# Turning the expert weights inside the attention bodies, and 40 instead of 16 early expert tiles

## The chip, the cores and the metric

The kernel runs on one core of a Trainium2 chip. The metric is the device time of one execution in microseconds (us). A difference of about 1% is what a measurement of this kernel can tell from no change.

## The reference

The input x holds 8 sequences of 512 tokens with 128 features, 4096 tokens in all. Two blocks follow one another, each inside `x = x + layernorm(block(layernorm(x)))`.

```python
# attention block (16 heads of 8), per sequence
xn = rms_norm(x, ln1_w); q, k, v = xn @ Wq, xn @ Wk, xn @ Wv   # q and k normalized per head
attn = softmax(where(causal, (q @ k.T + rel_bias[bucket]) * scale, -1e6))
y = (attn @ v) @ Wo + x
out = relu(rms_norm(y, ln2_w) @ W1) @ W2 + y                   # hidden 512
# mixture of experts (8 experts, inner size 352, two per token)
top_w, top_idx = top_k(softmax(x @ router_w.T), 2)
y = sum over the 2 chosen experts e of top_w * ((silu(x @ gate_e.T) * (x @ up_e.T)) @ down_e.T)
```

## The kernel before

**Bodies and slots.** The program is written out as ten bodies of 20 slots each, b = 0 to 9 and n = 0 to 19. Bodies 0 to 7 are attention bodies: in slot n of body b, TensorE makes the scores of one unit of heads of sequence b (L548 `scores`), ScalarE takes their exponentials (L801), VectorE or GpSimd multiplies them with the bias table (L1089, L357, L364, L365), and TensorE multiplies them with the values (L576). Around these, each body also prepares the queries and keys of a later sequence, carries sequence b-1 through the rest of its block (L614 `on_m1` on TensorE, L1091 `post`, `stats` and the lines L1298 to L1311 on VectorE), and routes sequence b-2: logits, `top2` (L1135), counts, `place` (L1152) which works out where each token goes, and `scatter` (GpSimd, L1400), 8 indirect DMAs that write the tokens into per-expert regions of `slots`. Bodies 8 and 9 have no attention units; they finish sequences 6 and 7.

**What sets the order.** Every engine runs its own list in order. The tables `PE_AT`, `ACT_AT`, `DVE_AT` and `POOL_AT` (L44 to L51) give the slot in which each engine does each step; the first dict holds for bodies 0 to 7, the second for 8 and 9. A step waits for its inputs on semaphores, and everything behind it on its engine waits too. SyncE's queue issues all ordinary DMAs, in order.

**The expert weights.** Gate, up and down weights arrive by three large DMAs (L452 to L455) after the last scores, since they land where keys, queries and bias table were. TensorE turns them in 68 transposes of 128x128, 17 lots of four blocks (L663 `weights`), two lots per slot from slot 4 of body 8 (`WEIGHTS_AT`). They go through the scores' PSUM, and ScalarE and VectorE copy the lots out in turn (L343 `copy_lot`) to `WALL`.

**The expert tiles.** There are 72 tiles of 128 token slots. One tile (the four functions named `step`) is a transpose of its tokens (L686), 6 gate and up products (L695), `silu` on ScalarE (L866), a product on VectorE (L1212 `hidden`), 3 down products (L705), and one evacuation (`evac_y`, L872); VectorE also copies the expert's weights (`select`, L1219, its copy is L1221), SyncE loads the tokens (L458 `load`, a ring of 8 buffers), and GpSimd writes the result by an indirect DMA (`put`, L1415), after which the buffer is free. Which expert a tile belongs to is read from a table in SBUF, made in two parts: `expert_tiles` and `slot_table` (L1176, L1191) make the first from the sequences placed so far, the second from all. The first 16 tiles (`EARLY`) are written out, one per slot, from slot 15 of body 8 (`EARLY_AT`) to slot 10 of body 9; in slot 11 the second table is made; the 56 others run in a loop of 8 tiles a round and a last round written out. Then the results are read back, normalized, added and stored.

Of the kernel before, what the change touches and what calls it, by code (L numbers as in the profile page):

```python
# [43 lines left out]
PE_AT = (dict(val=0, turn0=6, turn1=10, xt=-5, qk0=-4, qk1=-2, rx=1, logits=3, vsum=2, o0=4, o1=5, yt=6, wo=7, zt=8, h0=9, h1=10, h2=11, h3=12, ffn_a=13, ffn=13, count=16, peel00=8, peel01=9, peel10=11, peel11=12),  # L44
    dict(rx=0, logits=2, vsum=2, count=3, o0=5, o1=5, yt=6, wo=7, zt=8, h0=9, h1=10, h2=11, h3=12, ffn_a=12, ffn=15))
ACT_AT = (dict(val=3, seed=0, xt=-5, qk0=-4, qk1=-3, out0=15, out1=2, rx=1, rexp=16, yt=6, ysq=13, zt=8, h0=9, h1=10, h2=11, h3=12, xb2=5, part0=6, half0=8, last0=9, part1=10, half1=11, last1=12),
    dict(out1=3, rx=0, xb2=1, rexp=3, yt=6, zt=8, ysq=10, h0=9, h1=10, h2=11, h3=12))
DVE_AT = (dict(norm0=-2, norm1=0, norm2=1, xa=6, xar=-10, lg=1, top2=8, vsum=0, o0=2, o1=4, wo=6, ffn=12, ln=16, place=17, xb=18),
    dict(lg=2, top2=2, vsum=2, place=3, tab0=11, tab1=11, o0=4, o1=5, xa=6, wo=7, ffn=16, ln=18, xb=19))
# [20 lines left out]
def block_kernel(nc, x_d, ln1_d, wq_d, wk_d, wv_d, rel_d, scale_d, wo_d, ln2_d, w1_d, w2_d,  # L70
# [26 lines left out]
    with ExitStack() as ctx:  # L97
# [9 lines left out]
        arena = sb("arena", [P, 8192 + 6144 + 4096 + 2048 + 5120])  # L107
# [32 lines left out]
        XAR = sb("XAR", [P, T, D])  # L140
# [1360 lines left out]
```

## Time and profile before

| | us |
|---|---|
| median of 3 runs | 712.5 (709.31 to 716.69) |
| the profiled execution's own time | 714.42 |
| its span, from the first to the last instruction | 712.7 |
| TensorE busy in the span | 526.7 (74%) |
| VectorE busy | 474.4 (67%) |
| ScalarE busy | 373.3 (52%) |
| GpSimd busy | 341.0 (48%) |
| mean granted TensorE clock | 0.883 of full |

The profile gives each instruction's start and length on its engine (PE is TensorE, DVE VectorE, ACT ScalarE, POOL GpSimd, SP SyncE; "PEld" is TensorE's weight load), the idle time just before it and what ended that idle time. "<-remote" is a wait whose end the trace can't put down to an instruction of this core. Line numbers are those of the kernel.

### The profile page before, as it was taken

The page shows a single profiled execution, that of the slowest core. Times are in us where ns is not written, and L with a number is a line of the kernel's source. Part 1 is how long each engine was busy: PE and PEld are TensorE (multiplying, and loading weights), DVE is VectorE, ACT ScalarE, POOL GpSimd, SP SyncE. Part 2 cuts the span into 40 slices and gives each one's busy share as a digit, 9 for nine tenths or more (in the row PEclk, how much of TensorE's full clock was granted, in tenths as well). Part 3 has the DMA queues.
Part 4 walks back from the last instruction along what each step waited for, and adds up shares of the span by engine and source line. Part 5 has one row for each costly group of instructions (what it writes and reads, how often), then busy time and mean ns, then how long its engine had stood idle before and what let it go on. Part 6 is the DMA issues. An engine that isn't in the chain of part 4 may idle for free.

```text
span 712.7 us, 13915 instructions
## 1 busy us (share of the span) xinstructions
PE 526.7 (74%) x4396; PEld 378.8 (53%) x4397; DVE 474.4 (67%) x1407; ACT 373.3 (52%) x810; POOL 341.0 (48%) x363
## 2 busy tenths in 40 slices
PE   1437589799689798698796895577864999999600
PEld 1213245555455455355454552447754999999600
DVE  6616966689997998996976766545624555555371
ACT  1345576767567666567475662143521454555343
POOL 3022433543584673754745855512451444444374
PEclk9999899999899899779789895769976999999855
DMA  6883220312303312213204106201121222122192
GB/s 163 98 178 104 90 90 23 113 44 75 108 24 99 95 42 89 83 38 93 86 31 140 43 6 192 100 13 39 50 76 30 60 59 64 56 67 59 30 264 74
DMA packets 50936, 56.81 MB, mean 80 GB/s; under 512 B 7580, under 2 KB 44847, under 8 KB 48448
## 3 DMA queue, kind: packets, MB, share of 16 engines
q1 hardware_dynamic: 46528, 47.64, 24.6%
q0 software_dynamic: 4352, 8.47, 3.5%
q8 instruction: 30, 0.49, 0.3%
q14 instruction: 26, 0.21, 0.1%
HBM read 38.24 MB, written 18.37 MB: 79 GB/s over the span
## 4 chain that ended last, share of the span: by engine, by line
PE 42%; DVE 36%; POOL 5%; DMA 4%; issue 4%; ACT 3%; another core or an unknown queue 2%; SPq 1%; DVEq 0%; POOLq 0%; ACTq 0%
PE SC L695 13%; PE OA L705 6%; PE OA L576 5%; PE M L645 3%; DVE QK L1076 3%; PE M L610 3%; DVE STP L1124 2%; DVE arena L1089 2%; PE SC L558 2%; DVE XA L1024 2%; DVE arena L364 2%; DMA parts<-PP 2%; DVE arena L357 1%; DVE PSEL L1166 1%
## 5 line engine op out<-in xcount | busy, mean ns | idle before, releaser
L801 ACT ACTIVATE arena<-SC 128x1024 f32<-128x1024 f32 x160 | 162.7, 1028 | 87.6 <-PE SC L558 56.7
L576 PE MATMUL OA<-arena 128*32 128x256 f32 (+1 forms) x1536 | 102.6, 392 | 32.8 <-issue 30.7
L1418 POOL DMA_INDIRECT ytok<-YS,XG x72 | 70.8, 984 | 94.7 <-ACT YS L875 87.0
L695 PE MATMUL SC<-XART,arena 128*128 128x128 f32 (+1 forms) x864 | 112.2, 282 | 5.3 <-DVE arena L1221 5.3
L695 PEld LDWEIGHTS SC<-XART,arena 128*128 128x128 f32 (+1 forms) x864 | 104.3, 189 | 6.2 <-DVE arena L1221 6.2
L1215 DVE TENSOR_TENSOR QK<-PF,SC 128x256 f32<-128x256 f32 (+1 forms) x144 | 44.2, 348 | 69.1 <-ACT PF L869 61.4
L576 PEld LDWEIGHTS OA<-arena 128*32 128x32 f32 x1536 | 43.4, 119 | 78.7 <-issue 60.3
L1412 POOL DMA_INDIRECT slots<-XB,IDX x64 | 69.2, 1081 | 29.7 <-issue 21.3
L357 POOL TENSOR_TENSOR arena<-arena 128x512 f32<-128x512 f32 x32 | 46.6, 1455 | 73.5 <-ACT arena L801 73.5
L869 ACT ACTIVATE PF<-SC 128x256 f32<-128x256 f32 (+1 forms) x144 | 39.2, 324 | 76.3 <-issue 45.9
L705 PE MATMUL OA<-arena,QK 128*128 (+1 forms) x432 | 62.6, 283 | 8.2 <-ACT YS L875 7.1
L705 PEld LDWEIGHTS OA<-arena,QK 128*128 128x128 f32 (+1 forms) x432 | 56.2, 198 | 9.0 <-issue 9.0
L558 PE MATMUL SC<-arena 72*128 72x512 bf16 x128 | 45.7, 450 | 14.4 <-DMA arena<-parts 13.7
L1221 DVE COPY arena<-arena 128x704 f32 x72 | 38.3, 531 | 20.1 <-issue 17.9
L364 POOL TENSOR_TENSOR arena<-arena 128x512 f32<-128x512 f32 x32 | 41.6, 1299 | 17.1 <-ACT arena L801 16.9
L1089 DVE TENSOR_TENSOR arena<-arena 128x1024 f32<-128x1024 f32 x32 | 40.6, 1269 | 2.0 <-ACT arena L801 2.0
L1397 POOL TENSOR_SCALAR RZ<-MVP 128x4 f32<-128x4 f32 x16 | 11.7, 729 | 56.8 <-DVE MVP L1127 56.8
L1391 POOL TENSOR_TENSOR arena<-arena,CF 128x512 f32<-128x512 f32 x16 | 18.8, 1195 | 39.0 <-ACT CF L897 39.0
L562 PE MATMUL SC<-arena 72*128 72x384 bf16 x128 | 36.2, 336 | 0.3 <-ACT arena L801 0.3
L645 PE MATMUL M<-ZT,W 128*128 128x512 f32 x64 | 35.5, 637 | 0.3 <-ACT H1T L859 0.3
L875 ACT ACTIVATE YS<-OA,XG 128x128 f32<-128x128 f32 x72 | 26.5, 368 | 17.5 <-PE OA L705 5.1
L364 DVE TENSOR_TENSOR arena<-arena 128x512 f32<-128x512 f32 x32 | 24.0, 750 | 14.4 <-ACT arena L801 14.3
(204 smaller groups left out, 1055.4 us busy)
## 6 DMA issues: line engine op xcount, KB each, us to landing
arena<-parts SPq DMA_DIRECT2D x96, 192.0 KB
parts<-PP SPq DMA_DIRECT2D x16, 384.0 KB, 2.5
XG<-slots SPq DMA_DIRECT2D x72, 65.0 KB
arena<-ytok SPq DMA_DIRECT2D x16, 256.0 KB, 5.0
X<-in_L_attn_x SPq DMA_DIRECT2D x4, 512.0 KB, 4.9
arena<-toe SPq DMA_DIRECT2D x8, 256.0 KB, 11.1
out<-X SPq DMA_DIRECT2D x8, 256.0 KB, 2.3
arena<-in_L_ffn_down_w SPq DMA_DIRECT2D x1, 1408.0 KB, 6.3
```

Source lines behind the costliest of these rows:

```text
L357: return eng.tensor_tensor(v, v, tab, ALU.mult)
L364: return [eng.tensor_tensor(a, a, TAB[:, h0:h0 + 3:2, P:3 * P], ALU.mult), eng.tensor_tensor(z, z, TAB[:, h0:h0 + 3:2, P:2 * P], ALU.mult)]
L558: mm = pe.matmul(s[:, 512 * i:512 * i + 512], KS[0:ROWS, h, 0:P], QS[0:ROWS, h, :], start=True, stop=True)
L576: mm = pe.matmul(OA[32 * j:32 * j + 32, g // 2, q0:q0 + n], vals[:, t, 32 * h:32 * h + 32], probs(j), start=first, stop=last, skip_group_c ...
L645: mm = pe.matmul(M1[:, :], W1[:, P * c:P * (c + 1)], ZT[:, :], start=True, stop=True)
L695: mm = pe.matmul(SC[0:n, r % 2, 512 * m + P * c:512 * m + P * (c + 1)], WSEL[r % 2][:, I * m + i0:I * m + i0 + n], XGT[r % 2], start=True, ...
L705: mm = pe.matmul(OA[:, 0, 0:P], HTB[r % 2][0:n, P * c:P * (c + 1)], WALL[0:n, bass.ds(off + 2 * I + P * c, P)], start=c == 0, stop=c == NI ...
L801: act.activation(EB[u], SC[:, n % 2, :], ACT.Exp).then_inc(exp_done, 1)
L1089: dve.tensor_tensor(e, e, TAB[:, heads, P:3 * P], ALU.mult).then_inc(mul_dve, 1)
L1215: ins = dve.tensor_tensor(HTB[r % 2][0:k, c0:c1], SGB[r % 2][0:k, c0:c1], SC[0:k, r % 2, 512 + c0:512 + c1], ALU.mult)
L1412: pool.indirect_dma_start(out=slots_d.ap(), out_offset=bass.IndirectOffsetOnAxis(ap=IDX[r][:, k, t:t + 1], axis=0), in_=XB[r][:, t, k, :], ...
L1418: pool.indirect_dma_start(out=ytok_d.ap(), out_offset=bass.IndirectOffsetOnAxis(ap=XG[r][:, D + 1:D + 2].bitcast(I32), axis=0), in_=YS[r], ...
```

## The change

The weights are turned in 20 lots instead of 17, one lot per slot: seven lots (the blocks of experts 5 to 7) from slot 14 of body 6, the other 13 in slots 3 to 15 of body 7. They are staged in seven 512-wide buffers taken from the rings of the expert tiles and one new tensor, go through the PSUM bank `M0`, and ScalarE alone copies them out, neighbouring pieces joined. `WALL` moves to a part of SBUF that no longer overlaps keys, queries or table. The first table is made in slots 14 and 16 of body 7, from the six sequences placed by then, and 40 tiles are written out, one per slot from slot 0 of body 8. SyncE's zero padding rows go between the loads of tiles 34 and 35. For the table to be ready, `place` moves from slot 17 to 8 in the attention bodies and GpSimd's scatters from slots 18 to 26 (26 is slot 6 of the next body) to 7 to 14; several other entries of the tables move.

```diff
-DVE_AT = (dict(norm0=-2, norm1=0, norm2=1, xa=6, xar=-10, lg=1, top2=8, vsum=0, o0=2, o1=4, wo=6, ffn=12, ln=16, place=17, xb=18),
+DVE_AT = (dict(norm0=-2, norm1=0, norm2=1, xa=6, xar=-11, lg=0, top2=1, vsum=2, o0=4, o1=5, wo=6, ffn=13, ln=16, place=8, xb=18, tab0=14, tab1=16),
-POOL_AT = (dict(far=6, yroot=12, aroot=13, xroot=13, sc0=18, sc1=21, sc2=25, sc3=26),
+POOL_AT = (dict(far=6, yroot=12, aroot=14, xroot=17, sc0=7, sc1=11, sc2=11, sc3=14),
-WEIGHTS_AT = 4
-EARLY = 16
-EARLY_AT = 15
+WEIGHTS_AT = (14, 3)
+EARLY = 40
+PADS_AT = 35
...
-        for j, (dst, src) in enumerate(todo):
-            ins = copy(dst, src)
-        ins.then_inc(wt_free[i % 2], 1)
+        for k, c0, n, at in todo:
+            ins = copy(WALL[0:k, at:at + n], M0[0:k, c0:c0 + n])
+        ins.then_inc(wt_free, 1)
...
     def lots_at(b, n):
-        i = 2 * (n - WEIGHTS_AT)
-        return [(k, lots[k]) for k in (i, i + 1) if b == NB and 0 <= k < NWT]
+        u = NU * b + n
+        first, second = NU * (NB - 2) + WEIGHTS_AT[0], NU * (NB - 1) + WEIGHTS_AT[1]
+        i = u - first if u < first + NHI else u - second + NHI if u >= second else -1
+        return [i] if 0 <= i < NWT else []
     def early_tile(b, n):
-        s = n + NU * (b - NB) - EARLY_AT
-        return [s] if b >= NB and 0 <= s < EARLY else []
+        s = n + NU * (b - NB)
+        return [s] if 0 <= s < EARLY else []
...
+            def stage(i):
+                if i >= NST:
+                    sp.wait_ge(wt_full, i - NST + 1)
...
+                    sp.dma_start(WST[i % NST][:, 0:I], down_d[a]).then_inc(stg_in[i % NST], 16)
...
     sp.wait_ge(table_rdy, 1)
+    sp.wait_ge(wt_full, NWT)
     for r in range(2):
-        sp.wait_ge(scattered[r], 16 * (NT - (2 * T if r == (NB - 1) % 2 else 0)))
+        sp.wait_ge(scattered[r], 16 * (NT - 2 * T))
     for s in range(EARLY):
+        if s == PADS_AT:
+            sp.wait_ge(pad_rdy, 1)
+            for e in range(E):
+                row = sp.value_load(PADI[0:1, e:e + 1], min_val=0, max_val=DUMMY)
+                sp.dma_start(slots_d.ap()[bass.ds(row, P), :], PADX[:, :]).then_inc(pad_out, 16)
         load(s, s % RING, s // RING)
...
     def weights(i):
+        if i == 0:
+            pe.wait_ge(m0_free, USES0 * NB)
+        else:
+            pe.wait_ge(wt_free, i)
+        pe.wait_ge(stg_in[i % NST], 16 * (i // NST + 1))
...
     def early(s):
         if s == 0:
             pe.wait_ge(table_rdy, 1)
-            pe.wait_ge(o_out, 2 * NB)
+            pe.wait_ge(exp_done, NU * NB)
+            pe.wait_ge(o_out, 2 * NB - 1)
...
-                    if b >= NB and n == at["tab0"]:
+                    if b in (NB - 1, NB + 1) and n == at["tab0"]:
                         expert_tiles(b > NB)
```

How the lists of the engines change, at the three places that matter. In these rows `x4` is a count of like instructions in a row, and the sizes are the output's.

First TensorE, from the last units of body 7 into body 8, before. M1 receives the steps of the later block, OA the products with the values, SC the weights.

```order
L576 MATMUL OA<-arena 32x256 x8
L651 MATMUL M1<-IDN,XB0 128x128 x4
L576 MATMUL OA<-arena 32x256 x4
L576 MATMUL OA<-arena 32x128 x8
L576 MATMUL OA<-arena 32x256 x4
L655 MATMUL M1<-RT,XBT 128x8 x4
L627 MATMUL M1<-WQKV,XSUM 1x128
L659 MATMUL M1<-MM,TRI 128x32
L660 MATMUL M1<-MM,ONES 128x32
L673 MATMUL SC<-IDN,arena 128x128 x8
L624 MATMUL M1<-IDN,OS 128x128 x8
```

The same place now: after the last products of body 7 (OA) and the transpose of a sequence for routing (L684), the first expert tile stands at once, its two token transposes (L757, L715) and the first gate and up products (L724).

```order
L609 MATMUL OA<-arena 32x256 x8
L684 MATMUL M1<-IDN,XB0 128x128 x4
L757 MATMUL M0<-IDN,XGA 128x128
L715 MATMUL M0<-IDN,XGA 128x128
L724 MATMUL SC<-arena 128x128 x2
L724 MATMUL SC<-arena 96x128
```

The lots of transposes (L673 above) are gone from body 8; in their place stand the tiles, from its first slot on.

Then GpSimd. Before, from the second of the two roots of slot 13 of body 6 (L1397, L1398) on: the multiplications of slots 16 and 18 (L357, L364, L365), then the first scatter of sequence 4 (L1406 writes the destinations, L1412 the DMAs).

```order
L1397 TENSOR_SCALAR RZ<-MVP 128x4
L1398 TENSOR_TENSOR RZ<-RZ,MH 128x4
L357 TENSOR_TENSOR arena<-arena 128x2x256
L364 TENSOR_TENSOR arena<-arena 128x2x256
L365 TENSOR_TENSOR arena<-arena 128x2x128
L1406 IOTA XB0 128x8
L1412 DMA slots<-XB0,IDX0 33920x130 x2
```

Now, in body 7 from its slot 6: the multiplication, then the scatter of sequence 5 (L1429, L1435), then the multiplication of slot 8, that of slot 11, four scatter DMAs of slot 11, and the root of slot 12.

```order
L371 TENSOR_TENSOR arena<-arena 128x2x256
L1429 IOTA XB1 128x8
L1435 DMA slots<-XB1,IDX1 33920x130 x2
L378 TENSOR_TENSOR arena<-arena 128x2x256
L379 TENSOR_TENSOR arena<-arena 128x2x128
L371 TENSOR_TENSOR arena<-arena 128x2x256
L1435 DMA slots<-XB1,IDX1 33920x130 x4
L1420 TENSOR_SCALAR RZ<-SSY 128x4
```

A scatter, which waits for VectorE's `place`, now stands ahead of the multiplications of the first half of the body, where it stood behind those of the second half.

Last VectorE at the end of body 7, before: the second half of the multiplication of slot 17 (L365), then all of `place`, then `xb` (L1309).

```order
L365 TENSOR_TENSOR arena<-arena 128x2x128
L1156 TENSOR_REDUCE MX<-EX 128x4
L1157 RECIPROCAL MX<-MX 128x4
L1158 COPY XB1<-MX 128x4
L1159 TENSOR_TENSOR XB1<-MX,EX 128x4
L1162 TENSOR_TENSOR TB<-TB,M1 128x8 x4
L1163 TENSOR_TENSOR POS<-M1,TB 128x32
L1166 TENSOR_TENSOR PSEL<-OH,POS 128x32 x2
L1169 COPY TB<-TB 128x8
L1170 TENSOR_REDUCE POSF<-PSEL 128x8
L1173 CAST IDX1<-POSF 128x8
L1309 TENSOR_SCALAR XB0<-X,MVP,RZ 128x128 x4
```

Now: the end of the first table (L1237 to L1239, behind 18 other small ones), the layernorm step that was held behind it (L1327 to L1156), the multiplication, `xb` and the last multiplication.

```order
L1237 TENSOR_SCALAR NTF<-NTF 128x8
L1238 COPY AE<-NTF 128x1
L1239 TENSOR_TENSOR AE<-NTF 128x7
L1327 TENSOR_SCALAR A<-A,MVP,RZ 128x128 x4
L1331 TENSOR_TENSOR X<-X,A 128x512
L1153 BN_STATS STP<-X 128x6 x4
L1156 BN_AGGR MVP<-STP 128x2 x4
L378 TENSOR_TENSOR arena<-arena 128x2x256
L379 TENSOR_TENSOR arena<-arena 128x2x128
L1338 TENSOR_SCALAR XB0<-X,MVP,RZ 128x128 x4
L1118 TENSOR_TENSOR arena<-arena 128x1024
```

`place` has left the end of the attention bodies, and in body 7 the first table, 21 small instructions, has come in.

## Rows read from the trace of the kernel before

**Rows 1.** Busy time by stage: window, length, each engine's busy time (instructions), granted clock, DMA, GB/s.
```profile
439.00:483.00 44.00, 29.74 (x178) 22.22 (x171) 19.21 (x99) 13.53 (x62) 15.34 (x18) 0.71 0.22 70
...
488.00:540.00 52.00, 38.41 (x281) 36.76 (x280) 25.83 (x98) 18.29 (x59) 24.99 (x27) 0.87 0.18 51
540.00:553.00 13.00, 3.80 (x20) 3.35 (x20) 6.22 (x22) 1.27 (x5) 1.55 (x2) 0.61 0.11 31
553.00:669.00 116.00, 116.00 (x1047) 116.00 (x1046) 62.23 (x164) 59.51 (x219) 52.86 (x55) 1.00 0.20 58
```
**Rows 2.** The same view for one period of body 4 and of body 7.
```profile
226.90:278.85 51.95, 43.90 (x398) 26.45 (x396) 48.77 (x145) 34.94 (x58) 33.03 (x31) 0.93 0.26 85
...
378.95:422.90 43.95, 36.22 (x340) 20.05 (x339) 32.48 (x88) 26.13 (x39) 29.28 (x28) 0.92 0.21 65
```
**Rows 3.** Timeline of TensorE, last tiles: start, length, line, tile.
```profile
664.77 0.83 PE L705 MATMUL OA<-arena,QK 128*128 x6
...
666.88 0.83 PE L705 MATMUL OA<-arena,QK 128*128 x6
...
670.41 0.93 PE L705 MATMUL OA<-arena,QK 128*128 x6 [0.70 <-DVE QK L1215]
```
**Rows 4.** Timeline, where the last attention body ends and the first 16 tiles run.
```profile
437.44 1.22 DVE L1089 TENSOR_TENSOR arena<-arena 128x1024 f32<-128x1024 f32 x1
...
483.25 0.53 DVE L1221 COPY arena<-arena 128x704 f32 x1 [1.90 <-issue]
...
487.26 0.93 PE L705 MATMUL OA<-arena,QK 128*128 x6 [0.19 <-DVE QK L1215]
...
539.60 0.83 PE L705 MATMUL OA<-arena,QK 128*128 x6
```
**Rows 5.** Timeline, waits between 455 and 531 us that end from no visible instruction.
```profile
463.83 0.90 ACT L348 COPY arena<-SC 128x96 f32<-128x96 f32 x6 [8.41 <-remote]
...
526.11 0.54 ACT L869 ACTIVATE PF<-SC 128x256 f32<-128x256 f32 x2 [5.15 <-remote]
...
531.02 1.64 PE L705 MATMUL OA<-arena,QK 128*128 x6 [7.09 <-ACT YS L875]
```
**Rows 6.** Timeline of VectorE, first and last instruction of the second table.
```profile
540.92 0.16 DVE L1178 TENSOR_TENSOR NTF<-TB,EROW 128x8 f32<-128x8 f32 x1
...
545.81 0.18 DVE L1204 TENSOR_SCALAR SRI<-SRF 128x56 int32<-128x56 f32 x1
```
**Rows 7.** Groups by line and shape, weights: busy us, mean ns of one, idle before.
```profile
L673 PE MATMUL SC<-IDN,arena 128*128 128x128 f32 x44 | 8.6, 344 | 5.7 <-DVE arena L348 4.5 <-ACT arena L348 1.2
...
L676 PE MATMUL SC<-IDN,arena 128*128 128x128 f32 x16 | 3.4, 300 | 0.0
...
L676 PE MATMUL SC<-IDN,arena 128*96 128x128 f32 x8 | 2.3, 291 | 0.0
```
**Rows 8.** Timeline of TensorE, two lots back to back at full clock.
```profile
474.38 1.04 PE L676 MATMUL SC<-IDN,arena 128*128 128x128 f32 x8
```
**Rows 9.** Timeline of VectorE: `place` up to `xb`, then `top2` up to the next step.
```profile
431.92 0.18 DVE L1156 TENSOR_REDUCE MX<-EX 128x4 f32<-128x32 f32 x1
...
436.40 1.12 DVE L1309 TENSOR_SCALAR XB<-X,MVP,RZ 128x128 f32<-128x128 f32 x4
...
443.54 0.19 DVE L1140 TENSOR_REDUCE MX<-LG 128x4 f32<-128x32 f32 x1
...
446.29 0.27 DVE L1107 TENSOR_SCALAR VROW<-M 1x128 f32<-1x128 f32 x1
```
**Rows 10.** Timeline of GpSimd and SyncE: one scatter DMA, the 8 pads.
```profile
438.52 0.96 POOL L1412 DMA_INDIRECT slots<-XB,IDX  x1 [0.30 <-issue]
...
517.18 11.73 SPq L475 DMA_DIRECT2D slots<-PADX  x8
```
**Rows 11.** Groups by line and shape: the table loads of ScalarE before `silu`.
```profile
L869 ACT ACT_TABLE_LOAD x2 | 2.6, 1283 | 0.0
```
**Rows 12.** One line's instructions: shortest, median and longest in ns, in `place`.
```profile
L1166 DVE TENSOR_TENSOR PSEL<-OH,POS x16: 183/648/1308, 189.6 to 512.3; 128x32 f32<-128x32 f32 x16
```

More of the change, by code:

```diff
@@ L271, in block_kernel @@
         table_rdy = sem("table_rdy")
-        stg_in = [sem("gate_in"), sem("up_in"), sem("down_in")]
-        wt_full, wt_free = sem("wt_full"), [sem("wt_free0"), sem("wt_free1")]
+        stg_in = [sem(f"stg_in{i}") for i in range(NST)]
+        wt_full, wt_free = sem("wt_full"), sem("wt_free")
         xg_in = [sem(f"xg_in{i}") for i in range(RING)]
@@ L341, in pieces, with copy_lot @@
             return out
[L343 to L349 removed]
+        def copy_lot(copy, i):
+            todo = []
+            for j, blk in enumerate(lots[i]):
+                for k, c0, n, at in pieces(*blk):
+                    if todo and todo[-1][0] == k and todo[-1][3] + todo[-1][2] == at:
+                        todo[-1][2] += n
+                    else:
+                        todo.append([k, P * j + c0, n, at])
+            for k, c0, n, at in todo:
+                ins = copy(WALL[0:k, at:at + n], M0[0:k, c0:c0 + n])
+            ins.then_inc(wt_free, 1)
         def mul_first(eng, g, u):
@@ L419, in _ @@
                 sp.dma_start(CF[:, :], bass.AP(cfar_d, 0, [[0, P], [1, H]])).then_inc(bias_in, 16)
+            wrows = [w.rearrange("e i h -> (e i) h").rearrange("(n p) h -> p n h", p=P) for w in (gate_d, up_d)]
+            def stage(i):
+                if i >= NST:
+                    sp.wait_ge(wt_full, i - NST + 1)
+                kind, a, c = lots[i][0]
+                k = len(lots[i])
+                if kind == "gu":
+                    dst = WST[i % NST][:, 0:P * k].rearrange("p (n h) -> p n h", h=P)
+                    sp.dma_start(dst, wrows[a][:, c:c + k, :]).then_inc(stg_in[i % NST], 16)
+                else:
+                    sp.dma_start(WST[i % NST][:, 0:I], down_d[a]).then_inc(stg_in[i % NST], 16)
             def stack(b):
                 r = b % 2
+                if b == NB - 1:
+                    for i in range(NHI):
+                        stage(i)
                 for m in range(2):
@@ L430, in stack @@
                     hs = slice(8 * half, 8 * half + 8)
+                    if b == NB - 1 and half:
+                        for i in range(NHI, NHI + 4):
+                            stage(i)
                     if b > 0:
@@ L449, in _ @@
                 stack(b)
[L451 to L455 removed]
+            for i in range(NHI + 4, NWT):
+                stage(i)
             def load(s, r, it):
@@ L776, in _ @@
                             on_m1(b, k)
-                    for i, lot in lots_at(b, n):
-                        weights(i, lot)
+                    for i in lots_at(b, n):
+                        weights(i)
                     for s in early_tile(b, n):
```

133 lines of the change are left out of this document (56 added, 77 removed).

## The prediction

> **What bounds the kernel now.** I read the busy time by stage first, then the chain of work that ended last and the timeline around the seams between stages.
>
> From 553 to 669 us TensorE is busy all the time at full clock, 2.4 GHz: this is the loop over the expert tiles [rows 1]. Two tiles later stand 2.11 us apart (666.88 - 664.77), and the last tile's down products begin at 670.41 [rows 3]. 72 tiles at 2.11 us are 152 us. Whatever is saved ahead of the loop moves the loop forward, since nothing in the loop waits for anything else; the read-back behind it stays (712.7 - 670.4 = 42.3 us).
>
> Ahead of it lies a stage that is bound by no single engine. VectorE ends the last attention multiplication at 437.44 + 1.22 = 438.66 and copies the first tile's weights only at 483.25 [rows 4]: 44.6 us in which the weights are turned and sequences 6 and 7 go on, with TensorE busy 29.7 of 44 us at a mean clock of 0.71 [rows 1], a mixture of 1.2 and 2.4 GHz. Then the 16 first tiles run between the steps of sequence 7: down products of the first at 487.26, of the fifteenth interval at 539.60, 52.3 us for 15 intervals [rows 4], 3.5 us each instead of 2.11. Then 13 us in which TensorE has 3.8 us of work, while the second table is made and the first loads come back [rows 1, 6].
>
> In the attention bodies VectorE is the nearest to a bound: 48.8 of 51.95 us in body 4, but 32.5 of 43.95 us in body 7, which prepares no further sequence [rows 2].
>
> **The change part by part.** I build the time of the last tile's down products anew, in the clock of the profiled execution.
>
> *Start.* The point to move is 438.66, when VectorE leaves body 7.
>
> *Weights in bodies 6 and 7.* The 68 transposes remain (44 + 16 + 8, 14.3 us in the stage they leave, 291 to 344 ns each, mostly at the lower clock [rows 7]); at full clock eight take 1.04 us, 0.13 each [rows 8]. 43 of them, 13 lots, stand in slots 3 to 15 of body 7, where TensorE sets the pace before the feed-forward block; the other 25 stand in slots where TensorE waits for VectorE. 43 x 0.13 = 5.6 us at full clock, 43 x 0.344 = 14.8 at the slow mean, nothing if body 7's idle 7.7 us of TensorE (43.95 - 36.22 [rows 2]) took them. The granted clock there is 0.92, so I take +5.6. ScalarE copies 20 lots instead of half of 17; it is busy 26 of 44 us in body 7 [rows 2], so I count nothing more. If TensorE or ScalarE waited a slot for each lot, the staging DMAs being late, it would be 14.8 and above.
>
> *The end of body 7.* `place` goes, 436.40 - 431.92 = 4.5 us [rows 9], and the first table comes in; the second one took 5.1 us [rows 6], and the first is of like length (ten of its steps the same, eleven on 40 tiles instead of eight on 56). It stands ahead of the layernorm step, half of it under GpSimd's root. +5.1 - 4.5 and 0.5 for a root that is now waited for: +1.1.
>
> *Bodies 2 to 6.* `place` leaves VectorE's stretch at the body's end (-4.5) and `top2` enters its beginning (446.29 - 443.54 = +2.8 [rows 9]), so up to -1.7 us in each of five bodies, -8.5. Against it, GpSimd's queue now holds the multiplication of slot 8 behind a scatter that waits for `place`: from `place` two scatter DMAs of 1.26 us each [rows 10] and 2 us of multiplication must end before slot 11, 7.2 us later, where TensorE needs them. That is level, and could be 3 us late in six bodies, +18. Value 0, being near neither end.
>
> A row bears on this: `place`'s product L1166 takes 183 ns at its shortest and 1308 at its longest [rows 12], the long ones where GpSimd multiplies. The Trainium skill (SBUF — State Buffer, "Who interferes with whom") says that a VectorE instruction with two SBUF inputs and a GpSimd instruction that reads SBUF shut each other out for a whole instruction. By that rule `place`, now standing where GpSimd waits for it, would be about 2 us shorter in six bodies, and the sum 12 us less wherever VectorE is the bound; the trace agrees with the stall, but shows no `place` there.
>
> So VectorE leaves body 7 at 438.66 + 5.6 + 1.1 = 445.4. First down products 487.26 - 483.25 = 4.0 later, as before: 449.4. That the tokens are there costs nothing: sequences 0 to 5 are scattered in slots 7 to 14 of body 7, and the loads have some four slots.
>
> *Slots 1 to 14 of body 8.* 14 x 2.11 = 29.5. TensorE's other work there is 29.7 - 14.3 = 15.4 us [rows 1, 7]; TensorE being full, it adds fully. `silu` and the router's exponential now alternate in slot 3, too: two more table loads of 1.28 us [rows 11], +2.6. 47.5 in all, to 496.9. Ends: 40 if the other work ran at full clock (15.4 x 0.71 = 10.9) and hid the loads; 60 if VectorE's steps, 11 us there, came on top.
>
> *The next 16 intervals* are the stage of before: 52.3 less a stall of 7.1 us that ends at 531.02 [rows 5] is 45.2 for 15, so 48.3. To 545.2.
>
> *The last 9 intervals.* 19.0 and 2 us of the second table that doesn't fit beside the tiles: 21.0, to 566.2. The 13 us stage is gone, since 9 tiles now cover it.
>
> *Stalls.* ScalarE waited 8.4 and 5.2 us for something not shown [rows 5], both times while scatters and large DMAs ran. I expect one such stall of 7.1 us: 573.3. Ends 0 and 20.
>
> *Pads.* The 8 pads take SyncE 11.7 us [rows 10], some five slots, and now stand ahead of load 35. The ring is 8 tiles, of which the round trip of a buffer uses about four, and scatters of sequence 7 (8 x 1.26 = 10 us) make GpSimd late at the same time: +4, ends 0 and 11.7. To 577.3.
>
> *Entry to the loop*: the pipeline empties once at the join, +2. Then 32 x 2.11 = 67.5: 646.8.
>
> That is 670.4 - 646.8 = 23.6 us earlier. Span 712.7 - 23.6 = 689.1; the own time has 1.7 us around it, 690.8; the profiled execution is 0.27% above the median of the runs (714.42 to 712.5), so 689.
>
> The Trainium skill (Runtime: NRT & Kernel Launch, "Instruction fetch mechanics") says that code in a straight line is fetched ahead and that a block's boundary is mostly hidden. By that rule the 24 tiles more that are written out cost no stall; no row tells what the waits of 8.4 and 5.2 us were.
>
> **The rivals.**
>
> *A: better cover.* No stall (-7.1), no pad wait (-4), the transposes of body 7 in its idle time (-5.6): 672. For it: all three are waits that other work may hide. Against it: two of them were seen in this stage.
>
> *B: the tiles starve.* GpSimd's `yroot` in slot 7 of body 8 waits for ScalarE's squares of slot 10, with puts 6 to 9 behind it; each put frees the buffer of a tile eight later. With three scatters and root waits of some 6 us exposed in bodies 8 and 9, the time is 689 + 18 = 707. Against it: a ring of 8 is about 17 us deep.
>
> *C: slower, through GpSimd's queue in the bodies.* The scatter of slot 7 waits for `place` with multiplications behind it. If each of six bodies had to wait for all of `place` (4.5) and two DMAs (2.5), 7 us, it would cost 42 us: 731. It turns the result when the bodies lose over 4 us each. For it: the order of the two lists. Against it: GpSimd is busy 33 of 52 us, idle the rest [rows 2].
>
> *D: the tiles don't come early.* If the first table, which waits for six sequences, or the staging of the weights were late by 20 us, the 40 tiles would begin where the first 16 did: 709. Against it: all that the table needs is done by slot 8.
>
> **How the numbers follow.** Forecast 0.55 (680 to 699 with one term at either end), A 0.24, B 0.10, C 0.07, D 0.04. About 1%, 7 us, is what a measurement of this kernel can tell from no change. Faster by over 1%, under 705.4: the forecast, A, and half of B and D, 0.86. Within 1%: the other half, 0.07. Slower: C, 0.07. The range leaves out the far part of A and of C: 668 to 709.
>
> **What would show it.** In the profile of the changed kernel: the first down products near 449 us; no transposes of weights after body 7 and 43 of them at 0.13 to 0.2 us in it; 39 intervals to the fortieth tile in about 128 us; a loop of 2.11 us a tile; little empty TensorE time between the fortieth and the loop. ScalarE's two loads in slot 3 show as 1.28 us each. I am wrong if body 7 ends after 455, if tiles wait for token loads for more than 10 us in all, or if a period of the middle bodies is over 2 us longer or shorter than before.

## The result, and the profile after

The changed kernel takes 730.33 us (median of 10 runs, 727.78 to 732.38), the kernel before 715.05 in the same comparison: a ratio of 1.0228 [1.0202, 1.0254]. It is slower by 2.3%, where 3% faster was forecast. Medians are those of all executions of a run; ratios leave out executions in a slower state, over 1.5% above the fastest of the same kernel.

The profiled execution (727.2 us, its span 725.4) tells at once where to look. Both points of the forecast's sum can be read from it: the moment at which VectorE leaves body 7, and the way from there to the last tile. The first rows are the windows of one period of body 4 and of body 7, the same columns as in [rows 2].

```profile
241.47:296.45 54.98, 45.90 (x390) 27.02 (x388) 44.79 (x144) 33.61 (x56) 30.02 (x30) 0.88 0.23 71
405.06:460.65 55.59, 48.03 (x408) 29.37 (x410) 30.66 (x88) 35.42 (x78) 26.48 (x28) 0.88 0.36 96
```

A period was 51.95 us with VectorE busy for 48.77 of it [rows 2]; now it is 54.98 with VectorE busy for 44.79. VectorE has less to do and the body takes longer: it is no longer bound by VectorE's work but by waits. Body 7 went from 43.95 to 55.59. From the feed-forward steps of body 1 to those of body 6 there are five periods: 272.9 us (132.12 to 405.06), where before there were 248.5 (130.50 to 378.95). Both signs of being wrong that the forecast had named are there: body 7 ends after 455 (478.8), and a middle period is over 2 us longer.

The timeline after body 7: VectorE's last multiplication, then TensorE's down products (L734, L705 before) of tiles 1, 15, 27, 31, 40 and 72.

```profile
477.60 1.21 DVE L1118 TENSOR_TENSOR arena<-arena 128x1024 f32<-128x1024 f32 x1
...
485.59 0.83 PE L734 MATMUL OA<-arena 128*128 x6
...
537.61 0.83 PE L734 MATMUL OA<-arena 128*128 x6
...
582.00 1.64 PE L734 MATMUL OA<-arena 128*128 x6 [7.66 <-DVE arena L1244]
...
592.37 0.83 PE L734 MATMUL OA<-arena 128*128 x6
...
616.08 0.83 PE L734 MATMUL OA<-arena 128*128 x6
...
683.88 0.96 PE L734 MATMUL OA<-arena 128*128 x6 [0.70 <-DVE arena L1244]
```

Against the forecast's terms, each a difference of two of these rows:

| stretch | forecast | measured |
|---|---|---|
| VectorE leaves body 7 (438.66 before) | 445.4 | 478.8 (477.60 + 1.21) |
| to the first down products | 4.0 | 6.8 |
| tiles 1 to 15 | 47.5 | 52.0 |
| tiles 15 to 31, with one stall | 48.3 + 7.1 | 54.8 |
| tiles 31 to 40, with the pads | 21.0 + 4 | 23.7 |
| join and loop, 32 tiles | 2 + 67.5 | 67.8 |
| sum behind body 7 | 201.4 | 205.1 |

Behind body 7 the forecast is 4 us off: this part took 231.75 us before (670.41 - 438.66, [rows 3, 4]) and is 26.7 us shorter. Up to there the kernel is 33 us later than forecast and 40 later than before. So the loss is in the attention bodies, and it begins in the first ones, long before a weight is turned.

What changed in them shows at a body's head. TensorE and ScalarE at the beginning of body 5, the kernel after:

```profile
310.34 1.09 PE L684 MATMUL M<-IDN,XB 128*128 128x128 f32 x4 [3.02 <-DVE XB L1338]
312.20 1.84 PE L688 MATMUL M<-RT,XBT 128*128 128x8 f32 x8 [0.78 <-ACT XBT L887]
313.90 1.01 PE L591 MATMUL SC<-arena 72*128 72x512 bf16 x2
...
314.95 1.02 ACT L829 ACTIVATE arena<-SC 128x1024 f32<-128x1024 f32 x1 [2.89 <-PE SC L591]
```

`rx` (L684) stands in slot 0 now. It waits 3.02 us for the token rows that VectorE makes in the last slots of the body before; `logits` (L688) waits 0.78 for ScalarE, which has to copy what `rx` made; and only then come the scores of slot 1 (L591), on which ScalarE waits for its next exponential. The windows of the ten us around a body's head, 11 us behind the feed-forward steps in both, show the same, first before, then after:

```profile
290.00:300.00 10.00, 8.16 (x77) 4.64 (x77) 9.72 (x19) 6.03 (x10) 7.45 (x9) 0.83 0.24 76
```
```profile
307.50:317.50 10.00, 6.39 (x42) 3.93 (x42) 8.64 (x23) 4.04 (x7) 3.10 (x3) 0.59 0.31 100
```

TensorE issues 42 matmuls in place of 77, at a granted clock of 0.59 (mostly its lower level) for 0.83; ScalarE has 4.04 us of work for 6.03.

Rival C, GpSimd's queue, shows as well. The first row is the longest such wait in that body, the second all of them (the view of waits: what was waited for, us in all, times, longest):

```profile
336.03 1.79 POOL L1435 DMA_INDIRECT slots<-XB,IDX  x1 [3.88 <-DVE IDX L1202]
```
```profile
POOL slots L1435 <- DVE IDX L1202: 25.5, 6, 5.9
```

So there were two theories: **the head of the body** (TensorE is held by `rx` and `logits` in slot 0) and **GpSimd's queue** (rival C), and a third that the weights, the memory they moved to or the longer straight code slow the bodies.

### The profile page after: what moved, and what is told of

Its sections match the earlier page's. It is cut to its first block, busy times and chain, and to the rows that moved or that the text cites. A ratio compares the mean times of both kernels' runs of the same rounds, so it can differ in the third digit from the quotient of the medians.

```text
span 725.4 us, 13728 instructions
## 1 busy us (share of the span) xinstructions
PE 536.6 (74%) x4396; PEld 378.1 (52%) x4397; DVE 443.2 (61%) x1371; ACT 379.2 (52%) x810; POOL 339.3 (47%) x363
## 4 chain that ended last, share of the span: by engine, by line
PE 46%; DVE 22%; POOL 11%; issue 8%; ACT 7%; DMA 3%; DVEq 1%; SPq 1%; another core or an unknown queue 0%; POOLq 0%; ACTq 0%
PE SC L724 11%; PE OA L609 7%; PE OA L734 5%; POOL slots L1435 3%; PE M L643 3%; PE SC L595 2%; PE M L678 2%; ACT arena L829 2%; POOL RZ L1421 2%; DVE STP L1153 2%; PE SC L591 2%; PE M L563 2%; PE M L688 2%; DVE arena L1118 2%; DVE SS L1085 2%
## 5 line engine op out<-in xcount | busy, mean ns | idle before, releaser
L724 PE MATMUL SC<-arena 128*128 128x128 f32 (+1 forms) x864 | 112.2, 281 | 12.1 <-DVE arena L1250 11.9
L1441 POOL DMA_INDIRECT ytok<-YSA,XGA x72 | 73.2, 1017 | 101.1 <-ACT YSA L903 92.8
L724 PEld LDWEIGHTS SC<-arena 128*128 128x128 f32 (+1 forms) x864 | 103.5, 188 | 15.5 <-DVE arena L1250 14.2
L371 POOL TENSOR_TENSOR arena<-arena 128x512 f32<-128x512 f32 x32 | 41.7, 1304 | 127.1 <-ACT arena L829 126.9
L1244 DVE TENSOR_TENSOR arena<-arena,SC 128x256 f32<-128x256 f32 (+1 forms) x144 | 44.1, 348 | 75.3 <-ACT arena L897 59.2
L1435 POOL DMA_INDIRECT slots<-XB,IDX x64 | 68.6, 1071 | 41.5 <-DVE IDX L1202 25.5
L897 ACT ACTIVATE arena<-SC 128x256 f32<-128x256 f32 (+1 forms) x144 | 39.2, 325 | 85.9 <-issue 41.3
L734 PE MATMUL OA<-arena 128*128 (+1 forms) x432 | 61.6, 279 | 10.5 <-DVE arena L1244 10.5
L734 PEld LDWEIGHTS OA<-arena 128*128 128x128 f32 (+1 forms) x432 | 54.9, 194 | 11.7 <-issue 11.7
L378 POOL TENSOR_TENSOR arena<-arena 128x512 f32<-128x512 f32 x32 | 41.9, 1309 | 31.5 <-ACT arena L829 31.4
L591 PE MATMUL SC<-arena 72*128 72x512 bf16 x128 | 42.2, 424 | 13.9 <-DMA arena<-parts 11.6
L378 DVE TENSOR_TENSOR arena<-arena 128x512 f32<-128x512 f32 x32 | 26.6, 830 | 30.9 <-ACT arena L829 30.9
L371 DVE TENSOR_TENSOR arena<-arena 128x512 f32<-128x512 f32 x32 | 24.7, 773 | 17.5 <-ACT arena L829 17.4
L903 ACT ACTIVATE YSA<-OA,XGA 128x128 f32<-128x128 f32 x72 | 26.4, 367 | 14.4 <-PE OA L734 6.8
```

What stands on the lines that cost most here:

```text
L371: return eng.tensor_tensor(v, v, tab, ALU.mult)
L378: return [eng.tensor_tensor(a, a, TAB[:, h0:h0 + 3:2, P:3 * P], ALU.mult), eng.tensor_tensor(z, z, TAB[:, h0:h0 + 3:2, P:2 * P], ALU.mult)]
L591: mm = pe.matmul(s[:, 512 * i:512 * i + 512], KS[0:ROWS, h, 0:P], QS[0:ROWS, h, :], start=True, stop=True)
L724: mm = pe.matmul(SC[0:n, r % 2, 512 * m + P * c:512 * m + P * (c + 1)], WSEL[r % 2][:, I * m + i0:I * m + i0 + n], XGT[r % 2], start=True, ...
L734: mm = pe.matmul(OA[:, 0, 0:P], HTB[r % 2][0:n, P * c:P * (c + 1)], WALL[0:n, bass.ds(off + 2 * I + P * c, P)], start=c == 0, stop=c == NI ...
L1435: pool.indirect_dma_start(out=slots_d.ap(), out_offset=bass.IndirectOffsetOnAxis(ap=IDX[r][:, k, t:t + 1], axis=0), in_=XB[r][:, t, k, :], ...
```

## The experiments

Ratios are to the kernel before, measured in the same session, with 95% intervals; the change itself is 1.0228.

**The tables or the rest?** Two runs take the change apart. The first keeps the change but gives bodies 0 to 6 their old tables: an index of 0 for them, 1 for body 7 and 2 behind it, the last two with the change's numbers.

```diff
-    at = PE_AT[b >= NB]
+    at = PE_AT[stage_of(b)]
```

> The changed kernel with the tables of the kernel before for bodies 0 to 6, and its own for body 7 and behind; weights in bodies 6 and 7, 40 early tiles and the pads as changed. Both theories that lay the loss on the bodies' tables: periods of 48 to 52 us again, 730 - 36 = 694, between 684 and 700, which is faster than before by some 20 us. Weights, memory or the longer straight code slow the bodies: 722 to 732.

Measured: 700.31 us, 0.9811 [0.9773, 0.9848]. The second is the kernel before with the change's tables for the attention bodies (the first dictionary of `PE_AT`, `ACT_AT`, `DVE_AT` and `POOL_AT`) and nothing else.

> The kernel before with the change's tables for the attention bodies and nothing else: weights behind body 7, 16 early tiles, everything in memory where it was. Both theories that lay the loss on the tables: 30 to 36 us slower than before, 742 to 750 on a chip where before takes 712 to 715, the place at the end of body 7 gone (-4.5) included. Weights, memory or longer code: within 5 us of before.

Measured: 746.63 us, 1.0467 [1.0431, 1.0503], 33 us. This settles the third theory: the tables make the loss without any weight, tile or buffer moved, and the weights and early tiles make a gain without them. Body 7, which has the changed table in both, tells what the weights cost there (windows of its period, first with the weights, then without):

```profile
380.04:434.75 54.71, 46.84 (x412) 29.16 (x414) 31.57 (x102) 35.65 (x79) 33.07 (x35) 0.91 0.43 109
```
```profile
410.29:464.40 54.11, 42.86 (x340) 22.64 (x339) 31.47 (x87) 26.45 (x39) 29.21 (x29) 0.78 0.16 48
```

0.6 us in these two executions, for 4 us more of TensorE's time and 9 of ScalarE's. The two kernels differ in bodies 0 to 6 as well; the changed kernel, which has the same attention tables as the second in all bodies, takes 55.59 us with the weights, 1.5 more. Either way the weights lie in waits that the table made.

**Parts taken out of the change.** Here and below only the entries of the tables that change are printed, one line a table. One run undoes the head of the body, with `top2` in slot 5 (1 in the change, 8 before):

```diff
-PE_AT   rx=0, logits=0, vsum=4
+PE_AT   rx=1, logits=3, vsum=2
-ACT_AT  out1=3, rx=0
+ACT_AT  out1=2, rx=1
-DVE_AT  lg=0, top2=1, vsum=2, o0=4, o1=5
+DVE_AT  lg=1, top2=5, vsum=0, o0=2, o1=4
```

> The changed kernel with the routing steps of the bodies' first slots put back where the kernel before has them: TensorE's rx in slot 1, logits in 3, vsum in 2 (0, 0 and 4 in the change), and ScalarE's and VectorE's steps that belong to them; place stays in slot 8, the scatter in slot 7. TensorE theory (slot 0's rx and logits hold the scores of slot 1): TensorE's wait of 3.0 us for xb and the low clock behind it go, some 4 us in each of six bodies: 730 - 24 = 706, between 700 and 714. GpSimd theory (the scatter that waits for place holds the multiplication of slot 8): the bodies keep their 54 to 55 us, 726 to 733. If the bodies lose through the weights or the memory they moved to: 728 to 732.

Measured: 717.27 us, 1.0073 [1.0033, 1.0112]: 11 us of the loss are gone, not 24. The other moves one scatter:

```diff
-POOL_AT  sc0=7
+POOL_AT  sc0=8
```

> The changed kernel with one number different: the first scatter stands in slot 8, behind GpSimd's multiplication of that slot, not in slot 7 ahead of it. GpSimd theory: GpSimd waits for place after the multiplication, TensorE's wait for it in slot 9 goes; place's 4.5 us and the first pair of DMAs (2.5) no longer count, 3 to 6 us in each of six bodies: 694 to 712. TensorE theory: bodies stay at 54 to 55 us, 726 to 732. Weights or memory: 728 to 732.

Measured: 726.35 us (719.01 to 731.08), 1.0126 [1.0063, 1.0188]; the runs spread too far to say more than that some 1% may be gone. The trace of the run that undid the head shows what is waiting now (the view of waits):

```profile
PE M L692 <- DVE Y L1140: 25.0, 6, 4.4
...
DVE A L1146 <- POOL RZ L1421: 26.7, 6, 4.9
```

TensorE's `count` (L692) waits for its PSUM bank, which VectorE empties behind `top2`; and VectorE waits for a root of GpSimd's that stands behind scatters. The second looked like the queue theory's missing part, so all scatters were spread, with the head of the body undone and without:

```diff
-POOL_AT  sc0=7, sc1=11, sc2=11, sc3=14
+POOL_AT  sc0=8, sc1=12, sc2=14, sc3=17
```

> The changed kernel with the routing steps of the bodies back as in the run before (e1_route_back) and all four pairs of scatters spread behind GpSimd's other work of their slots: slots 8, 12, 14 and 17 for 7, 11, 11 and 14, so that neither the multiplication of slot 8 nor the roots of slots 12, 14 and 17 stand behind a pair. If GpSimd's queue is the second cause: VectorE's wait for yroot (26.7 us in six bodies of e1_route_back) and TensorE's for GpSimd's products (9.3) go, 717 - 27 = 690, between 686 and 704. If the routing steps on TensorE are the only cause: 717, within 4.

Measured: 745.06 us, 1.0422 [1.0358, 1.0485]: 25 us slower than without the spreading, where a gain of 27 was expected. VectorE's wait for the root is gone, but TensorE's wait for GpSimd's multiplications is 21.0 us in all (9.3 before the spreading); why the whole is slower no run shows.

> The changed kernel with the scatters alone spread to slots 8, 12, 14 and 17; rx and logits stay in slot 0. If the queue is a cause of its own: VectorE's wait for yroot (24.1 us in the run with one scatter moved) goes, 726 - 24 = 702 where nothing else is late in its place, 702 to 716. If TensorE's slot 0 alone sets the body: 722 to 730.

Measured: 729.40 us, 1.0205 [1.0146, 1.0263]: no gain, although no scatter waits for `place` any more (the row of 25.5 us has no counterpart in its view of waits). Taking these parts out gave back 11 us of the loss at most. That what is left was tuned to go with the part taken out may be why; it is not shown.

**Parts added to the kernel before.** The tables fall into three groups and one entry that none of them holds, ScalarE's `xb2`, the second copy of the token rows (slot 5 before, 1 in the change). Head of the body alone:

```diff
-PE_AT   rx=1, logits=3, vsum=2
+PE_AT   rx=0, logits=0, vsum=4
-ACT_AT  out1=2, rx=1
+ACT_AT  out1=3, rx=0
-DVE_AT  lg=1, vsum=0, o0=2, o1=4
+DVE_AT  lg=0, vsum=2, o0=4, o1=5
```

> The kernel before with one group of the change's tables: rx and logits in slot 0 on TensorE (1 and 3), vsum in 4 (2), and the steps of ScalarE and VectorE that drain them; top2 stays in 8, place in 17, the scatters in 18 to 26. TensorE theory: TensorE waits 3 us for xb at every body's start and runs at 1.2 GHz after it, 2 to 5 us in each of six bodies: 714 + 12 to 30 = 726 to 744. Queue theory: 714, within 4.

Measured: 742.87 us, 1.0438 [1.0389, 1.0486], 31 us. TensorE's waits at `rx` and `logits` are 7.2 and 4.7 us in all, less than half of it. In the ten us around the head of body 5 the granted clock is 0.50, its lower level, where the kernel before had 0.83:

```profile
303.00:313.00 10.00, 8.09 (x40) 5.32 (x40) 8.71 (x20) 2.24 (x4) 4.16 (x6) 0.50 0.31 95
```

How much of the 31 us is the low clock and how much the new order, no run separates. The early `place` alone:

```diff
-PE_AT   count=16
+PE_AT   count=7
-ACT_AT  rexp=16
+ACT_AT  rexp=7
-DVE_AT  top2=8, place=17
+DVE_AT  top2=1, place=8
-POOL_AT sc0=18, sc1=21, sc2=25, sc3=26
+POOL_AT sc0=7, sc1=11, sc2=11, sc3=14
```

> The kernel before with another group: top2 in slot 1 (8), TensorE's count and ScalarE's exponential in slot 7 (16), place in 8 (17), the scatters in 7, 11, 11 and 14 (18, 21, 25, 26); routing steps where they were. Queue theory: place and two DMAs ahead of the multiplication of slot 8, four DMAs ahead of yroot: 3 to 5 us in six bodies, 714 + 18 to 30 - 4 = 728 to 740. TensorE theory: 710 to 716, the place at the end of body 7 saved.

Measured: 761.87 us, 1.0695 [1.0632, 1.0758], 49 us. The same without its last pair of lines, so that the scatters stay:

> As e11_place_alone, but the scatters stay in slots 18, 21, 25 and 26. Queue theory: GpSimd no longer waits for place, so the loss of e11_place_alone goes: 708 to 716. If VectorE's and TensorE's steps (top2 ahead of the outputs, count in the middle of the body) make the loss, it stays: within 4 us of e11_place_alone.

Measured: 761.68 us, 1.0679 [1.0606, 1.0753], 48 us. The rest of the tables (preparation and feed-forward steps):

```diff
-PE_AT   val=0, turn0=6, turn1=10, xt=-5, zt=8, h0=9, peel00=8, peel01=9, peel10=11, peel11=12
+PE_AT   val=3, turn0=5, turn1=9, xt=-4, zt=9, h0=10, peel00=7, peel01=8, peel10=10, peel11=11
-DVE_AT  xar=-10, ffn=12
+DVE_AT  xar=-11, ffn=13
-POOL_AT aroot=13, xroot=13
+POOL_AT aroot=14, xroot=17
...
```

> The kernel before with what is left of the change's tables: the preparation of the next sequence (turns, parts, values) and the feed-forward steps moved by a slot or so, out0 in 18, aroot in 14, xroot in 17; routing, place and scatters where they were. Both theories: 714, within 5. A loss of 10 us or more means that neither theory has the whole cause.

Measured: 718.59 us, 1.0094 [1.0061, 1.0126], 7 us.

The pair of runs with the early `place` bears on GpSimd's queue. With the scatters early, GpSimd waits 47.3 us for the indices; with them late, 7.6 us:

```profile
POOL slots L1412 <- DVE IDX L1173: 47.3, 7, 9.2
```
```profile
POOL slots L1412 <- DVE IDX L1173: 7.6, 1, 7.6
```

The times are the same. Rival C's mechanism, the wait for `place`, has fallen: GpSimd does wait, and multiplications stand behind, and the time is the same without it. The order of GpSimd's queue still matters to TensorE: its waits at the products with the values (L576) that the profile puts down to nothing visible ("issue") are 47.8 us in all with the scatters early and 31.7 with them late. Part of that comes back in other waits of TensorE; how the times come out equal no run shows.

What the early `place` costs is told by the same run with late scatters: VectorE and TensorE at the head of body 5.

```profile
324.13 1.85 DVE L1141 TENSOR_TENSOR EQ<-LG,MX 128x32 f32<-128x32 f32 x1
...
328.39 0.69 DVE L364 TENSOR_TENSOR arena<-arena 128x512 f32<-128x512 f32 x1
...
329.71 0.49 DVE L1099 TENSOR_TENSOR YN<-M,RD 128x128 f32<-128x128 f32 x2
```
```profile
330.25 1.11 PE L624 MATMUL M<-IDN,OS 128*128 128x128 f32 x4 [4.36 <-DVE YN L1099]
```

`top2` in slot 1 takes VectorE from 323.9 to 328.4; the multiplication of slot 2 (L364) and the output step (L1099) stand behind it, and TensorE's next output transposes wait 4.36 us for the latter. That wait is 30.7 us in all, 6.7 before.

**Which step?** Five runs closed in. `rx` alone in slot 0 of the kernel before:

```diff
-PE_AT   rx=1
+PE_AT   rx=0
-ACT_AT  rx=1
+ACT_AT  rx=0
```

> The kernel before with rx alone in slot 0 on TensorE and ScalarE (1 before); logits in slot 3, vsum in 2, all else as before. In the run with the whole group rx waited 7.2 us in six bodies and logits 4.7. If the wait for the token rows makes the loss: 714 + 12 to 30. If it is logits, with their wait for ScalarE and their place ahead of the scores: 712 to 720.

Measured: 718.79 us, 1.0107 [1.0029, 1.0186], 8 us with an interval from 2 to 13, where the waiting of `rx` was to make 12 to 30. So `rx` alone does not make the group's 31 us; what `logits`, `vsum` and the outputs, moved with it, cost one by one no run separates. The changed kernel with both steps one slot later:

```diff
-PE_AT   rx=0, logits=0
+PE_AT   rx=1, logits=1
-ACT_AT  rx=0
+ACT_AT  rx=1
```

> The changed kernel with rx and logits in slot 1 (0 in the change), behind the scores of that slot and the products of the body before; vsum, top2, place and the scatters as changed. If the loss is that the scores of slot 1 stand behind rx, logits and their waits: ScalarE gets its exponential earlier, 3 us in each of six bodies, 730 - 18 = 712, between 706 and 720. If it is the low clock or the later steps: 726 to 732.

Measured: 718.26 us, 1.0077 [1.0032, 1.0122]: moving two steps by one slot, behind that slot's scores, takes back 1.5% of the 2.3, 11 us, while GpSimd's wait for the indices stays (27.8 us in all). Both of the groups that were costly alone, together, without the rest:

> The kernel before with both groups, the routing steps of slot 0 and the early top2, count, place and scatters. The tables with the rest made 33 us, the slot-0 group 30, place alone 49, the rest 6. If the early place costs nothing once its routing is early: 714 + 24 to 34. If the two losses add: 714 + 60 and more.

Measured: 761.76 us, 1.0692 [1.0615, 1.0769], 49 us. The losses neither add, nor does the one take the other away; and with the rest, which alone costs 7, and `xb2` they come to 33. The traces show one wait that the rest takes away. In the run with two groups TensorE's products in slot 19 (L576) begin when GpSimd ends its multiplication of slot 16 (L357), which stands behind a root (`xroot`, slot 13) that waits for VectorE, and behind the two scatter DMAs of slot 14:

```profile
315.92 1.27 POOL L357 TENSOR_TENSOR arena<-arena 128x512 f32<-128x512 f32 x1
```
```profile
317.30 1.94 PE L576 MATMUL OA<-arena 128*32 128x256 f32 x16 [6.82 <-issue]
```

The rest puts `xroot` in slot 17, behind that multiplication. All such waits, first with two groups, then with all the tables:

```profile
PE OA L576 <- issue: 48.1, 7, 9.0
```
```profile
PE OA L576 <- issue: 9.8, 6, 3.6
```

That goes with the 16 us between the two runs, but no run moves `xroot` alone; and with the rest alone the same wait falls from 30.7 to 0.5 us while the time grows by 7. And `top2` in slot 5, first with the early `place` and late scatters, then in the changed kernel with `rx` and `logits` in slot 1:

```diff
-DVE_AT  top2=1
+DVE_AT  top2=5
```

> e12_place_old_scatters (the kernel before with top2, count and place early and the scatters where they were) with top2 in slot 5 instead of 1, behind the multiplications of slots 2 and 4 and both output steps. If top2 at the body's head makes the 49 us: TensorE's wait for the outputs (30.7 us) goes back to some 7, 762 - 25 to 40 = 722 to 737. If count or place in the middle of the body makes them: 758 to 764.

Measured: 747.12 us, 1.0451 [1.0381, 1.0520]: 16 us of 48 are back, less than expected. In the view of waits (its profile is of the longest of four executions, 754.08 us) TensorE's wait for the outputs is down to 10.3 us, but the wait of `count` (L659, 4.7 us in the run with `top2` in slot 1) is up:

```profile
PE M L659 <- DVE Y L1111: 23.6, 6, 5.8
...
PE M L624 <- DVE YN L1099: 10.3, 8, 3.4
```

> e15_rx_slot1 (the changed kernel with rx and logits in slot 1) with top2 in slot 5 instead of 1. If top2's place is a second cause in the changed kernel: 718 - 6 to 12 = 706 to 712. If, that late, it holds count and the feed-forward steps instead, as in e1_route_back where TensorE waited 25 us for count's bank: 715 to 724.

Measured: 751.86 us, 1.0500 [1.0421, 1.0579], 30 us worse than with `top2` in slot 1. This is not the order that the expectation had in mind: the changed kernel's second output step is in slot 5 as well, and `top2` stands ahead of it there, so it holds the outputs again (in the profiled execution, the longest of four, TensorE waits 26.3 us in all for them). Behind both output steps, as in the run that undid the head of the body and in the one with late scatters, it holds `count` (25.0 and 23.6 us), and with it the bank through which the feed-forward steps pass; yet the first of these two takes 717 us and the second 747. So either place of `top2` makes TensorE wait, and what that costs hangs on the rest of the order.

**Body 7 and the pads.** Three runs start from the one that is faster than before. With its body 7 mended as in the run that undid the head of the body, and the scatters spread:

> e4_old_bodies (the old tables for bodies 0 to 6) with body 7 mended too: its routing steps in slots 1 to 3 and its scatters in slots 8, 12, 14 and 17. If the same two causes make body 7 take 54.7 us (43.9 before): 46 to 48, so 700 - 8 = 692, between 688 and 696. If the 13 lots of weights cost it: 700, within 3, since the lots stay.

Measured: 705.47 us, 0.9885 [0.9822, 0.9948]. Body 7's period fell to 51.5, but what it won was lost behind it: the first tile waits for its tokens, whose last scatter was put in slot 17.

```profile
453.36 0.45 PE L765 MATMUL M<-IDN,XGA 128*128 128x128 f32 x1 [5.94 <-DMA XGA<-slots]
```

With the scatters of body 7 in slots 8, 9, 12 and 13:

> The old tables for bodies 0 to 6 (as e4_old_bodies), in body 7 the routing steps of TensorE in slots 1 to 3 and the scatters in slots 8, 9, 12 and 13, so that the tokens' loads don't wait for a pair in slot 17 as they did for 5.9 us in e8_old_bodies_body7. Body 7 at 50 to 51 us (54.7 in e4_old_bodies), no wait of the first tile for its tokens: 700 - 4 = 696, between 692 and 699. If body 7's steps don't matter: 700.

Measured: 700.69 us, 0.9847 [0.9774, 0.9919]; body 7 takes 53.1 us and the time is that of the run it starts from. Last, the pads:

```diff
-PADS_AT = 35
+PADS_AT = 39
```

> e4_old_bodies with one number different: the pads stand ahead of load 39, not of load 35. In e4_old_bodies ScalarE waits 6.2 and 2.3 us at 545 to 554 for nothing that the trace shows, some 36 tiles in. If the pads make that wait, it moves by four tiles (8 us) or goes, 694 to 700; if it belongs to its place in the written-out code, it stays at the same tile and the time within 3 us of 700.

Measured: 702.57 us, 0.9838 [0.9780, 0.9896], the same time, though the gap between two tiles is 5.4 us at tile 29 in its profile, 10.0 at tile 27 in that of the run it starts from. There, with the pads ahead of load 35, ScalarE's stall ends at 551.46, and SyncE's pads begin at 561.89, after it, so the pads' own transfers cannot make it:

```profile
551.46 0.54 ACT L905 ACTIVATE arena<-SC 128x256 f32<-128x256 f32 x2 [6.19 <-remote]
```
```profile
561.89 8.01 SPq L515 DMA_DIRECT2D slots<-PADX  x8
```

The version that beats both kernels is thus the change with the old tables in bodies 0 to 6: 0.981 of the time before.

## Why the prediction was wrong

*Bodies 2 to 6: the step that failed.* It was valued at 0, with ends of -8.5 and +18. The profile of after has +24.5 in the five periods to body 6 and another 11.6 in the period of body 7, and the tables alone make 33 us. The step added up what VectorE's list loses and gains (`place` out, `top2` in) and then looked at one queue, GpSimd's, for what stands behind a moved instruction. It did not ask the same of TensorE and of VectorE itself. To bring `place` from slot 17 to slot 8, its whole chain had to come forward: token rows, `rx`, `logits`, `top2`, `count`. Each link passes from one engine to another, and `rx` and `logits` were put ahead of the scores, `top2` ahead of a multiplication and the outputs. Alone in the kernel before, the head of the body costs 31 us and the early `place` with `top2` costs 48; both exceed the upper end of 18. In the changed kernel the head is worth 11 us (two runs), a third of the 33; the early `place` was not undone there by itself.

*Rival C* had the time, 731, and the condition (over 4 us in each body), and the wait it named is there, 25.5 us. But its mechanism is not the cause, and that its time fits is luck: the run with the early scatters and the run without them take the same 762 us, and the change without that wait takes 729.4. What GpSimd's queue does to TensorE by its other steps is a different matter and stays open.

*The rule on shared access.* The Trainium skill (SBUF — State Buffer, "Who interferes with whom") says that a VectorE instruction with two SBUF inputs and a GpSimd instruction that reads SBUF shut each other out; from it the forecast estimated that `place` would be some 2 us shorter where GpSimd waits beside it. The trace agrees: L1195 takes 183 to 193 ns in all 16 cases, where it took up to 1308 [rows 12], and `place` as a whole 2.4 us (332.85 to 335.25) for some 4.5. The sum did not fall with it, since VectorE was no longer the bound.

```profile
L1195 DVE TENSOR_TENSOR PSEL<-OH,POS x16: 183/190/193, 170.3 to 563.8; 128x32 f32<-128x32 f32 x16
```

*Weights in bodies 6 and 7*, +5.6: all 68 transposes lie between 406.4 and 462.9, and cost 0.6 to 1.5 us where the changed table makes the body long. One took 273 ns at the median, where 0.13 to 0.2 us was forecast, but most of that fell into waits. The term was too large here; what they would cost in a body of 44 us no run shows.

*The end of body 7*, +1.1: from its feed-forward steps to VectorE's last multiplication it is 18.2 us (478.8 - 460.65) for 15.8, so +2.4.

*Slots, stall, loop*: right within 5 us a term and 4 in the sum, the errors of the first 15 tiles (+4.5) and of the pads (nothing seen of their 4) among them. The one stall forecast is there, 10.0 us between tiles 26 and 27 in place of 2.1; its size was carried over from before without a cause, so that it fits is luck. The Trainium skill (Runtime: NRT & Kernel Launch, "Instruction fetch mechanics") says that straight-line code is fetched ahead and that a block's boundary is mostly hidden, and the forecast took from it that 24 more tiles of code cost no stall; whether this stall is one of code, no run here shows.

*Rivals A, B and D* were about the part behind body 7. A's better cover is there for the weights and the pads, not for the stall; the tiles do not starve, and they begin as soon as body 7 lets them. Their prices were small beside the step that failed.

*What stays open.* How the 33 us divide. The groups cost 31, 48 and 7 us alone, the first two 49 together and all three with `xb2` 33, so the rest of the tables, a loss by itself, gives back 16 us beside the other two. The wait behind `xroot` is a candidate; no run tests it. And what TensorE, VectorE and ScalarE wait for at tile 27.

## What to carry to other kernels

A step that ends a chain of dependencies cannot be moved alone: count every link of the chain that must come forward with it, and for each, on its own engine, what stands behind it at its new place, before the work saved is counted. When the busiest engine's busy time falls while its period grows (48.8 of 52.0 to 44.8 of 55.0 here), stop adding up work and read the waits at the head of the period. In a schedule tuned by hand, test a part by adding it to the old order as well as by taking it out of the new one, and take neither number for its share: the head of the body was worth 11 us taken out and 31 added, and the three groups, added one at a time, come to 86 us where together, with `xb2`, they make 33.

## What the runs showed of the hardware

A stall that the profile cannot name. Between the down products of tiles 26 and 27 lie 10.0 us in the changed kernel, in the run that undid the head of the body, in the one that moved one scatter, and in the one with the old bodies, though that tile comes at 582.00, 570.22, 582.44 and 554.93 us. In six other runs with 40 early tiles the longest gap behind the sixteenth tile is 5.4 to 8.7 us, at tile 28 or 29. ScalarE's wait there ends from nothing that the profile names:

```profile
580.63 0.54 ACT L897 ACTIVATE arena<-SC 128x256 f32<-128x256 f32 x2 [8.29 <-remote]
```

It was there in kernels that were faster than before as in those that were slower. In every one of these ten runs the gap ends 3.3 to 6.4 us after GpSimd starts the last of the eight scatter DMAs of sequence 7, and in the four with 10.0 us it is 3.3 us each time (here 582.00):

```profile
578.70 0.96 POOL L1435 DMA_INDIRECT slots<-XB,IDX  x1 [0.30 <-issue]
```

Those scatters stand in slots 4 to 6 of body 9, beside tiles 25 to 27, and ScalarE's two long waits of before [rows 5] also ended in the middle of a row of scatter DMAs (450.32 to 464.26 and 515.10 to 527.86 us). So the stall goes with the scatters at least as well as with the tile; no run moves the one without the other, and the cause stays open.

More work went with a better clock of TensorE. With the same tables, body 7 has 42.86 us of TensorE's work at a granted clock of 0.78 without the weights, and 48.03 us at 0.88 with them, while body 6 has 0.87 in both; the period is 1.5 us longer. And a queue's long wait need not show in the time: GpSimd waits 47.3 us for indices with multiplications behind it, or 7.6, and the kernel takes 762 us both ways.
